# Layer-norm bias on VectorE, one denominator and one up tile moved, and a layer norm of eight blocks as a pipeline

## The diff under test

There are three edits in the attention stage and one behind it. The addition of the layer-norm bias goes from ScalarE, where it stood last in slot 6, to VectorE, where it follows the scaling. In slot 7 VectorE reduces and inverts the denominator of half 0 before it lays the mask of half 1, not behind it. In slot 0 TensorE issues the second linear up tile (i = 1) behind the turn of half 1, not ahead of it. In the separate layer norm the loop of eight blocks is written out as a pipeline, with two buffers or four of each kind, two banks for the means and two for the variances, and one table load of ScalarE ahead of the blocks.

```diff
@@ -1091,7 +1091,7 @@
                 if cur and e in V_AT.get(h, {}):
                     values(it, h, e, V_AT[h][e])
                 if prev2:
-                    if h == 0:
+                    if h == 0 and e != 1:
                         linear_up(it - 2, e)
                     if h == 1:
                         down(it - 2, e)
@@ -1130,6 +1130,8 @@
                     extra(it, h, 1, cur, prev, prev2)
                     if turned:
                         turn(it, h - 4, 1)
+                    if h == 0 and prev2:
+                        linear_up(it - 2, 1)
                     if h == 7 and prev:
                         gate_up(it - 1, 2, it, cur)
                     if cur:
@@ -1209,10 +1211,6 @@
                 act.activation(rstd[:, :], bank_f[:, :], ACT.Ln, bias=const["eps"][:, 0:1]).then_inc(lv_ready.sem, 1)
                 act.wait_ge(lv_ready.sem, lv_ready.at(ft, 1))
                 act.activation(rstd[:, :], rstd[:, :], ACT.Exp, scale=-0.5).then_inc(rstd_ready.sem, 1)
-
-            def add_bias(ft):
-                act.wait_ge(xh_ready.sem, xh_ready.at(ft, 1))
-                act.activation(xn[:, :], xn[:, :], ACT.Identity, bias=chan[:, 1:2]).then_inc(xn_ready.sem, 1)
 
             def gelu(ft, i):
                 r = slice(0, HR[i])
@@ -1260,8 +1258,6 @@
                         exponential(it, h - 3, 1)
                     if 2 in v:
                         copy_values(it, v[2])
-                    if h == 6 and prev:
-                        add_bias(it - 1)
 
             act.preload_act_table_set(EXP_LN_SET)
             act.wait_ge(zeroed.sem, 5)
@@ -1336,6 +1332,10 @@
                 ve.wait_ge(rstd_ready.sem, rstd_ready.at(ft, 1))
                 ve.scalar_tensor_tensor(out=xn[:, :], in0=cen[:, :], scalar=chan[:, 0:1], in1=rstd[:, :],
                                         op0=ALU.mult, op1=ALU.mult).then_inc(xh_ready.sem, 1)
+
+            def add_bias(ft):
+                ve.wait_ge(xh_ready.sem, xh_ready.at(ft, 1))
+                ve.tensor_scalar(xn[:, :], xn[:, :], chan[:, 1:2], None, ALU.add).then_inc(xn_ready.sem, 1)
 
             def gated(ft, i):
                 r = slice(0, HR[i])
@@ -1372,16 +1372,17 @@
                         if h < 7:
                             denominator(it, h - 3, 0)
                         center(it, h - 3, 1)
+                        if h == 7:
+                            denominator(it, h - 3, 0)
                         if cur or h < 2:
                             lay_mask(it, h - 2, 1)
-                        if h == 7:
-                            denominator(it, h - 3, 0)
                     if prev2 and h == 0:
                         gated(it - 2, 2)
                     if prev and h == 4:
                         residual(it - 1, (it + SEQS - 1) % SEQS)
                     if prev and h == 6:
                         scale_normed(it - 1)
+                        add_bias(it - 1)
 
             ve.memset(xs[HD:P, 0:1], 0.0)
             ve.memset(fs[HD:P, 0:1], 0.0).then_inc(zeroed.sem, 1)
@@ -1468,12 +1469,13 @@
 
     with ExitStack() as ctx:
         m = Memory(ctx, nc, prefix)
-        res = m.sb("res", [P, T])
-        cen = m.sb("cen", [P, T])
-        sq = m.sb("sq", [P, T])
-        lv = m.sb("lv", [P, T])
-        rstd = m.sb("rstd", [P, T])
-        bank = [m.bank(f"bank{i}") for i in range(2)]
+        res = m.sb("res", [P, 2, T])
+        cen = m.sb("cen", [P, 4, T])
+        sq = m.sb("sq", [P, 2, T])
+        lv = m.sb("lv", [P, 2, T])
+        rstd = m.sb("rstd", [P, 2, T])
+        bank_m = [m.bank(f"bank_m{i}") for i in range(2)]
+        bank_v = [m.bank(f"bank_v{i}") for i in range(2)]
         res_ready, mean_ready, cen_ready = m.counter("res_ready"), m.counter("mean_ready"), m.counter("cen_ready")
         sq_ready, var_ready, lv_ready = m.counter("sq_ready"), m.counter("var_ready"), m.counter("lv_ready")
         rstd_ready, x_written = m.counter("rstd_ready"), m.counter("x_written")
@@ -1481,35 +1483,81 @@
 
         @block.tensor
         def _(pe):
-            with pe.Fori(0, SEQS) as b:
+            def mean(b):
                 pe.wait_ge(res_ready.sem, b + 1)
-                pe.matmul(bank[0][:, :], const["mean"][:, :], res[:, :], start=True, stop=True).then_inc(mean_ready.sem, 1)
+                if b >= 2:
+                    pe.wait_ge(cen_ready.sem, b - 1)
+                pe.matmul(bank_m[b % 2][:, :], const["mean"][:, :], res[:, b % 2, :],
+                          start=True, stop=True).then_inc(mean_ready.sem, 1)
+
+            def variance(b):
                 pe.wait_ge(sq_ready.sem, b + 1)
-                pe.matmul(bank[1][:, :], const["mean"][:, :], sq[:, :], start=True, stop=True).then_inc(var_ready.sem, 1)
+                if b >= 2:
+                    pe.wait_ge(lv_ready.sem, b - 1)
+                pe.matmul(bank_v[b % 2][:, :], const["mean"][:, :], sq[:, b % 2, :],
+                          start=True, stop=True).then_inc(var_ready.sem, 1)
+
+            for k in range(SEQS + 1):
+                if k < SEQS:
+                    mean(k)
+                if k >= 1:
+                    variance(k - 1)
 
         @block.scalar
         def _(act):
-            with act.Fori(0, SEQS) as b:
-                act.preload_act_table_set(EXP_LN_SET)
+            def square(b):
                 act.wait_ge(cen_ready.sem, b + 1)
-                act.activation(sq[:, :], cen[:, :], ACT.Square).then_inc(sq_ready.sem, 1)
+                if b >= 2:
+                    act.wait_ge(var_ready.sem, b - 1)
+                act.activation(sq[:, b % 2, :], cen[:, b % 4, :], ACT.Square).then_inc(sq_ready.sem, 1)
+
+            def inverse_deviation(b):
                 act.wait_ge(var_ready.sem, b + 1)
-                act.activation(lv[:, :], bank[1][:, :], ACT.Ln, bias=const["eps"][:, 0:1]).then_inc(lv_ready.sem, 1)
+                if b >= 2:
+                    act.wait_ge(x_written.sem, b - 1)
+                act.activation(lv[:, b % 2, :], bank_v[b % 2][:, :], ACT.Ln, bias=const["eps"][:, 0:1])\
+                   .then_inc(lv_ready.sem, 1)
                 act.wait_ge(lv_ready.sem, b + 1)
-                act.activation(rstd[:, :], lv[:, :], ACT.Exp, scale=-0.5).then_inc(rstd_ready.sem, 1)
+                act.activation(rstd[:, b % 2, :], lv[:, b % 2, :], ACT.Exp, scale=-0.5).then_inc(rstd_ready.sem, 1)
+
+            act.preload_act_table_set(EXP_LN_SET)
+            for k in range(SEQS + 1):
+                if k < SEQS:
+                    square(k)
+                if k >= 1:
+                    inverse_deviation(k - 1)
 
         @block.vector
         def _(ve):
-            with ve.Fori(0, SEQS) as b:
-                x = xT[:, bass.ds(b * T, T)]
-                ve.tensor_tensor(res[:, :], x, x0T[:, bass.ds(b * T, T)], ALU.add).then_inc(res_ready.sem, 1)
+            def add(b):
+                if b >= 2:
+                    ve.wait_ge(cen_ready.sem, b - 1)
+                    ve.wait_ge(mean_ready.sem, b - 1)
+                x = xT[:, b * T:(b + 1) * T]
+                ve.tensor_tensor(res[:, b % 2, :], x, x0T[:, b * T:(b + 1) * T], ALU.add).then_inc(res_ready.sem, 1)
+
+            def center(b):
                 ve.wait_ge(res_ready.sem, b + 1)
                 ve.wait_ge(mean_ready.sem, b + 1)
-                ve.tensor_tensor(cen[:, :], res[:, :], bank[0][:, :], ALU.subtract).then_inc(cen_ready.sem, 1)
-                ve.wait_ge(cen_ready.sem, b + 1)
+                if b >= 4:
+                    ve.wait_ge(x_written.sem, b - 3)
+                ve.tensor_tensor(cen[:, b % 4, :], res[:, b % 2, :], bank_m[b % 2][:, :], ALU.subtract)\
+                  .then_inc(cen_ready.sem, 1)
+
+            def write_x(b):
                 ve.wait_ge(rstd_ready.sem, b + 1)
-                ve.tensor_tensor(x, cen[:, :], rstd[:, :], ALU.mult).then_inc(x_written.sem, 1)
-
+                ve.tensor_tensor(xT[:, b * T:(b + 1) * T], cen[:, b % 4, :], rstd[:, b % 2, :], ALU.mult)\
+                  .then_inc(x_written.sem, 1)
+
+            add(0)
+            add(1)
+            for k in range(SEQS + 2):
+                if k < SEQS:
+                    center(k)
+                if k + 2 < SEQS:
+                    add(k + 2)
+                if k >= 2:
+                    write_x(k - 2)
 
 
 def expert_phase(nc, prefix, xT, const, w, out):
```

## The program it belongs to

```python
def local_attention(q, k, v):        # 16 heads of 64, windows of 32 queries and 64 keys
    sim = jnp.einsum('bhwie,bhwje->bhwij', bq, bk2) * QK_SCALE
    sim = jnp.where(mask, -jnp.finfo(sim.dtype).max, sim)
    attn = jax.nn.softmax(sim, -1)
    return jnp.einsum('bhwij,bhwje->bhwie', attn, bv2)

def ffn_layer(x, g, bln, W1, b1, W2, b2):
    mu = x.mean(-1, keepdims=True)
    var = ((x - mu) ** 2).mean(-1, keepdims=True)
    xn = (x - mu) / jnp.sqrt(var + 1e-05) * g + bln
    hg = xn @ W1 + b1
    a, gate = jnp.split(hg, 2, -1)
    return a * jax.nn.gelu(gate, approximate=False) @ W2 + b2

for i in range(6):
    x = attn_layer(shift_tokens(x), ...) + x
    x = ffn_layer(shift_tokens(x), ...) + x

def _layernorm(x, axis=-1, eps=1e-05):
    m = jnp.mean(x, axis=axis, keepdims=True)
    v = jnp.var(x, axis=axis, keepdims=True)
    return (x - m) / jnp.sqrt(v + eps)
```

## The kernel as it stood

| what | number |
|---|---|
| median of three runs | 5614.18 us |
| profiled execution, its own time | 5614.01 us |
| its span in the trace | 5612.1 us |
| TensorE busy (matmul) | 5032.5 us, 90% |
| VectorE busy | 4228.8 us, 75% |
| ScalarE busy | 3587.7 us, 64% |
| GpSimd busy | 3942.2 us, 70% |
| one stretch of 80 us inside the attention stage (2000 to 2080 us): TensorE, VectorE, ScalarE, GpSimd busy | 77.35, 64.01, 55.99, 62.33 us |
| stretch 4560 to 4640 us, with the separate layer norm in it: granted clock of TensorE | 0.54 |
| separate layer norm, first and last instruction of VectorE begin | 4563.68 and 4630.1 us |

### Profiler output for the unedited kernel

One profiled execution on the slowest core, in us unless ns is written; L12 is line 12 of the kernel. 1 busy time (PEld: TensorE's weight loads), 2 busy tenths in 40 slices (PEclk: granted clock), 3 DMA queues, 4 the chain that ended last, 5 costly groups with the idle time before them and its releaser, 6 DMA issues. The chain is left out here.

```text
span 5612.1 us, 115070 instructions
## 1 busy us (share of the span) xinstructions
PE 5032.5 (90%) x35572; PEld 2620.9 (47%) x35572; DVE 4228.8 (75%) x7371; ACT 3587.7 (64%) x6073; POOL 3942.2 (70%) x3460
## 2 busy tenths in 40 slices
PE   6777699999999999999999999999999966777798
PEld 2323255555555555555555555555555522332243
DVE  5777577877787778777878787878787835777666
ACT  5666467677766776777667766776677645666333
POOL 5777677777777777777777777777777715877400
PEclk8999899999999999999999999999999978999899
DMA  0000233334333443334333443334333300000000
GB/s 25 1 1 0 64 97 98 96 99 111 99 96 95 109 105 96 95 98 112 101 95 97 109 106 95 97 97 114 99 97 97 99 18 11 1 1 0 19 6 9
DMA packets 288616, 401.74 MB, mean 72 GB/s; under 512 B 99673, under 2 KB 107341, under 8 KB 288021
## 3 DMA queue, kind: packets, MB, share of 16 engines
q1 hardware_dynamic: 288468, 400.27, 28.3%
HBM read 24.72 MB, written 2.10 MB: 5 GB/s over the span
## 5 line engine op out<-in xcount | busy, mean ns | idle before, releaser
L1436 POOL TENSOR_TENSOR at_qn<-at_t,at_rn 128x512 f32<-128x512 f32 x768 | 961.4, 1273 | 575.9 <-ACT at_rn L1171 410.4
L1179 ACT ACTIVATE at_pr<-at_sc 128x384 f32<-128x384 f32 x768 | 396.3, 516 | 660.7 <-DVE at_sc L1306 660.2
L1302 DVE TENSOR_REDUCE at_mx<-at_bank_s 128x4 f32<-128x384 f32 x768 | 424.9, 553 | 510.8 <-PE at_bank_s L1006 509.4
L1006 PEld LDWEIGHTS at_bank_s<-at_qk 64*64 64x64 f32 x12288 | 530.7, 133 | 581.0 <-issue 581.0
L645 POOL TENSOR_TENSOR s_hc<-s_h,s_csb 128x512 f32<-128x512 f32 x512 | 637.0, 1268 | 234.1 <-DVE s_h L549 208.0
L1443 POOL TENSOR_TENSOR at_pr<-at_pr,at_rden 128x384 f32<-128x384 f32 x768 | 634.9, 827 | 219.4 <-DVE at_rden L1325 218.8
L1006 PE MATMUL at_bank_s<-at_qk 64*64 64x96 f32 x12288 | 676.0, 249 | 0.0
L262 PE MATMUL s_bank_y<-s_hc,ident 128*128 128x512 f32 x1024 | 543.6, 658 | 56.7 <-DVE s_y L507 56.7
L1417 POOL TENSOR_TENSOR at_sq<-at_sq 128x512 f32<-128x512 f32 x384 | 487.4, 1269 | 96.0 <-ACT at_sq L1161 96.0
L1016 PEld LDWEIGHTS at_bank_t<-ident,at_pr 128*96 128x96 f32 x3072 | 346.1, 126 | 405.1 <-issue 383.4
L1320 DVE TENSOR_REDUCE at_den<-at_pr 128x4 f32<-128x384 f32 x768 | 422.1, 550 | 142.9 <-ACT at_pr L1179 134.9
(11 more groups left out here) (189 smaller groups left out, 9703.4 us busy)
## 6 DMA issues: line engine op xcount, KB each, us to landing
at_qk<-at_qn SPq DMA_DIRECT2D x1536, 128.0 KB, 2.4
at_vals<-at_vtok SPq DMA_DIRECT2D x384, 192.0 KB, 2.5
at_vals<-at_vtok SPq DMA_DIRECT2D x384, 128.0 KB, 2.5
at_vals<-at_vtok SPq DMA_DIRECT2D x288, 64.0 KB, 2.1
at_xs<-xT SPq DMA_DIRECT2D x48, 128.0 KB, 2.3
at_w_qk<-in_at_w_qkv SPq DMA_DIRECT2D x96, 64.0 KB, 2.1
at_fs<-xT SPq DMA_DIRECT2D x48, 128.0 KB, 2.2
at_xs<-xT SPq DMA_DIRECT2D x48, 127.8 KB, 2.4
```

The lines of the kernel that those rows point to most:

```text
L1006: mm = pe.matmul(bank_s[f][rows, i * KB:(i + 1) * KB], qk[rows, r, u, 0, LOOK + c:LOOK + c + QB], qk[rows, r, u, 1, c:c + KB], start=False ...
L1436: pool.tensor_tensor(qn[:, j, half, :], t[:, j, 2 * half, :], rn[:, :], ALU.mult)\
```

## On the chip

The kernel now needs 1.2% less time.

The changed kernel takes 5548.79 us (median of four runs, 5539.37 to 5556.13), against 5613.57 us before: ratio 0.9883, 95% interval 0.9867 to 0.9900, or 64.8 us less. The forecast was 5559 us with a range of 5530 to 5577.

The account below looks back on a forecast made before the run. It took a chain beside TensorE to bound the attention stage and latency to bound the separate layer norm. 5614 - 21 (turn off the chain) - 34 (layer norm pipeline) = 5559 us, range 5530 to 5577.

Parts of the forecast that it names:

- the three waits of TensorE: Attention stage: waits for bias 0.91, probabilities 0.76, gated tile 0.63 us a pass; 108 us over 47 passes, not expected saved.
- a chain on ScalarE and VectorE: Attention pass, beside TensorE from the scores of slot 6; bias and moved denominator are not on it, the turn leaves it.
- every step that the forecast named: Inverse deviation and norm, rotation, Gelus with table loads either side, exponentials, denominator waiting 0.97 us for ScalarE, rotation, gated tile.
- the turn would be what leaves the chain: Attention stage, turn behind the up tile: about 0.45 us a pass leaves the chain, 21 us over 47 passes.
- The separate layer norm: Latency-bound phase of 67 us, 8.5 us a block; as a pipeline its slowest engine sets the pace: 33 us, 34 less.
- the clock: TensorE in the pipelined layer norm: 40 us at half clock, 24 at full; full clock returns part of the way, 33 us.
- the pace: Pipelined layer norm at full clock: all three engines need about 2.1 us a block, so the phase takes 24 us.
- The strongest way to the other side: Bias on VectorE delays rotation 0.7 us a pass, 33 us more; half the layer norm gain kept: 5630 us; slower 2%.

## Afterwards

### Why the prediction was right, and which term was mis-sized

**The main cause.** The change saves 64.8 us (5613.57 to 5548.79 us, ratio 0.9883, interval 0.9867 to 0.9900). The layer norm between the stages, written as a pipeline, saves most of it: alone it saves 48 us (5567.71 against 5615.76 us), as its phase falls from 67.1 to 20.5 us. The second linear up tile, moved behind the turn, alone saves 18 us (5597.82 us). The bias on VectorE and the earlier denominator together save nothing (5616.94 us). 48.1 + 17.9 - 1.2 = 64.8 us: the parts add up to the whole. As their intervals reach 5 to 9 us to either side, it is luck that they do so to 0.1 us.

**That the three waits of TensorE would not be saved: right.** Before, TensorE waited 0.91 us a pass for the bias, 0.76 us for the probabilities and 0.63 us for the gated tile, which would be 108 us over 47 passes. The forecast counted 21 us, on the ground that a chain on ScalarE and VectorE runs beside TensorE from the scores of slot 6 to the first gated tile. A pass went from 80.05 to 79.61 us, and 47 x 0.44 = 20.7 us; from the first scaling of the stage's layer norm to the last the traces have 19.6 us less. With bias and denominator alone a pass takes 80.06 us: 0.91 us for the bias became 0.97 us for the first Gelu (from 0.20), and what left the wait for the probabilities (0.59 us) came to the wait for the gated tile (0.59 us). The chain itself was probed from both sides. One more matmul in slot 7 left the pass at 79.62 us, though TensorE was already busy 77.9 of 80 us. One more Gelu there, on an engine busy 55 of 80 us, made it 80.19 us. This shows that ScalarE at the first Gelu is on the chain and TensorE ahead of it is not. That the chain begins at the scores of slot 6 and takes every step that the forecast named is read from the timeline; no run tested it. The bias and the denominator were not run apart either.

**That the turn would be what leaves the chain: right, in place and size.** The turn took about 0.45 us between the up tile and the next matmul. With the up tile moved alone a pass gets 0.44 us shorter, and the up tile still starts when VectorE has the gated tile ready. The wait of TensorE ahead of it, 0.63 us, was not the measure of the gain.

**The separate layer norm: mechanism right, gain put too small.** The forecast had the phase at 33 us, 34 us less; it takes 20.6 us, 46.5 us less. This is the mis-sized term, by 12 us, which is more than the 10 us by which the total lies under the forecast. Two things went into it. The larger, 33 - 24 = 9 us, is the clock: the forecast let TensorE run at half clock for about half of the phase, between 40 us at half clock throughout and 24 us at the full clock. In the trace the granted clock is 0.69 in the first 5.1 us and 1.00 from 4553.7 us on, over 14.8 us. The other 3.4 us lie between the 24 us and the 20.6 us. 8 x 0.2 = 1.4 us of them are the pace, put at 2.1 us a block and measured as 1.92 us; the other 2 us are filling and draining. The pace is shorter since successive operations of ScalarE and of VectorE overlap a little and each of the two does three of them in that time.

The Trainium skill's "TensorE: Matmul & The Clock Gate" (Part 1: The HAM clock gate) says that the throttled clock is the default state and that activity releases it. The two traces and one more run agree: at a granted clock of 0.52 the serial loop took 67.1 us, and with idle gaps of TensorE filled by useless matmuls the same serial loop had a clock of 0.97 and took 53.8 us. So 13.3 of the 46.5 us are the clock and 33.2 us the overlap. The table loads that the pipeline saves are no part of it: in the serial loop ScalarE still waited 3.05 us for VectorE behind a load.

**The strongest way to the other side did not come about.** It was that the bias on VectorE would push the rotation back by 0.7 us a pass. These are two rows of the changed kernel's slot 6 and 7:

```profile
4075.37 0.49 DVE L1338 TENSOR_SCALAR at_xn<-at_xn,at_chan 128x512 f32<-128x512 f32 x1
4076.04 0.56 DVE L1316 TENSOR_REDUCE at_den<-at_pr 128x4 f32<-128x384 f32 x1 [0.18 <-ACT at_pr L1181]
```

VectorE adds the bias in 0.49 us and then still waits 0.18 us for ScalarE's exponential. Before, it waited 0.70 us there, and ScalarE added the bias right behind that exponential:

```profile
4093.00 0.71 ACT L1215 ACTIVATE at_xn<-at_xn,at_chan 128x512 f32<-128x512 f32 x1
4093.12 0.55 DVE L1320 TENSOR_REDUCE at_den<-at_pr 128x4 f32<-128x384 f32 x1 [0.70 <-ACT at_pr L1179]
```

On VectorE the addition lies wholly in that wait, so the rotation behind it starts no later. The operation is also shorter than the 0.71 us that it took on ScalarE, and than the scaling of the same 128x512 fp32 elements on VectorE (0.74 us). The Trainium skill's "VectorE: DVE Perf Modes" (Mode 2×_2P — use both read ports for one tensor) says that an fp32 `tensor_scalar` between SBUF buffers can run at twice the rate of a `tensor_tensor`. The durations, 0.49 against 0.69 us for the additions of the separate layer norm (`ln_res`, both operands in SBUF), point that way, but no run here separates the mode from the fixed part of an instruction.

**What moves without the change.** From the end of the separate layer norm to the end of the program nothing was changed, yet the profiled executions differ by 4.5 us there (981.3 and 985.8 us). The eight traces at hand, of the kernels before and after and of the six variants, fall into two groups there: five took 981.3 to 983.0 us, and three 985.8 to 986.7 us. Before, and then after (columns: us, then busy us of TensorE, of its weight loads, of VectorE, ScalarE and GpSimd, the granted clock, DMA share, GB/s):

```profile
4630.80:5612.10 981.30, 779.06 (x1904) 322.53 (x1904) 668.12 (x1068) 489.59 (x774) 474.41 (x384) 0.93 0.02 7
```
```profile
4568.50:5554.30 985.80, 786.26 (x1904) 325.52 (x1904) 668.10 (x1067) 490.13 (x774) 474.44 (x384) 0.92 0.02 7
```

TensorE is busy 7.2 us longer at a slightly lower granted clock, and VectorE and ScalarE are as busy as before within 0.6 us. The long group holds the changed kernel, but also the kernel with the up tile alone and the one with the filled gaps, and the short group holds the changed kernel with one more matmul. So the 4.5 us do not follow the change. The part ahead of the attention stage, up to its first scaling, is the same code as well and took 803.1 to 810.6 us. What decides in an execution which of these times comes about stays open. Such shifts are why the medians, and not one pair of traces, carry the 64.8 us: the four runs of the changed kernel spread over 17 us.

### What to carry to other kernels

A wait of the busiest engine is a gain only if what it waits for moves too. Follow it back to where the helper itself last waited for that engine: between the two points the helpers' chain can be the length, and then an edit that doesn't shorten the chain, or take the busy engine's work out of line with it, only moves the wait. A cheap probe is to add one instruction at the place in question: here one more matmul left the pass at 79.6 us and one more Gelu made it 0.58 us longer, so the chain through ScalarE is what to shorten there, though TensorE is the busiest. No run here shortened it.

A short serial phase between long stages pays twice when it is made a pipeline: for the overlap, and for the TensorE clock that its gaps had cost.

### What the runs showed of the hardware that was not expected

Useless matmuls made a serial loop faster: four more a block took the block from 8.5 to 6.60 us, since the two on the path went from 2.08 to 1.12 us.

The same 18 matmuls met two different clocks, and not because of the change. The last feed-forward, behind the last attention pass, has little work for TensorE. From the last scaling to the beginning of the separate layer norm, before and then after:

```profile
4545.40:4563.60 18.20, 11.59 (x18) 3.55 (x18) 3.75 (x5) 5.70 (x7) 0.00 (x0) 0.79 0.00 0
```
```profile
4526.60:4547.80 21.20, 15.40 (x18) 4.50 (x18) 4.20 (x6) 4.58 (x5) 0.00 (x0) 0.61 0.00 0
```

The stretch takes 3.0 us longer at a granted clock of 0.61 than at 0.79. That looks like a price of the change. The kernel with the pipeline alone, whose attention stage is that of before, and then the changed kernel with one more matmul in slot 7 show that it is not:

```profile
4540.60:4562.30 21.70, 15.27 (x18) 4.58 (x18) 3.73 (x5) 5.67 (x7) 0.00 (x0) 0.62 0.00 0
```
```profile
4520.50:4538.40 17.90, 12.00 (x20) 3.95 (x20) 4.24 (x6) 4.61 (x6) 0.00 (x0) 0.84 0.00 0
```

The first, without the edits, has the slow stretch, and the second, with all of them, the fast one. So the 15.8 us by which the changed kernel's trace reaches the separate layer norm earlier understate the stage: up to the last scaling it was 18.8 us, and from the first scaling to the last 19.6 us. A difference of 3 us between two single traces says nothing of an edit here.
